# Gated cross-attention and feed-forward on one core: transfer order, filler count, and two orders of work in the opening stage

## The diff under test

The context moves ahead of the query weights on its queue; the fillers go from eight to nine; two of the four pieces of W0 are made before VectorE's wait for the folded values, not behind it; and the lo pass of the first four accumulators of the first half runs accumulator by accumulator, with the signal after each.

```diff
-WARM_UP = 8
+WARM_UP = 9
@@ block.sync
+            sp.dma_start(ctx_small_sb[:], ctx_small).then_inc(ctx_in, 16)
             sp.dma_start(wq_sb[:], wq).then_inc(wq_in, 16)
-            sp.dma_start(ctx_small_sb[:], ctx_small).then_inc(ctx_in, 16)
             sp.dma_start(wvT_sb[:], wvT).then_inc(wv_in, 16)
@@ block.vector
             softmax_max(0, [0])
+            dve.wait_ge(k0_in, 16)
+            subtract_W0(0, 0)
+            subtract_W0(1, 0)
             dve.wait_ge(wfc_in, 16)
             evacuate_V2(0)
             scale_step = value_scale(0, [0])
-            dve.wait_ge(k0_in, 16)
-            subtract_W0(0, 0)
-            subtract_W0(1, 0)
             residual(0, [0], scale_step)
@@ block.tensor, mlp, part == 0
-                    for i, ready in enumerate((first_hi_done, first_lo_done)):
-                        for k in range(KD):
-                            pe.wait_ge(W0_done, k + 1)
-                            pe.wait_ge(ready, k + 1)
-                            for m in range(NF):
-                                last = nc.tensor.matmul(hid[m][:, 0:width], W0[:, k, m * P:(m + 1) * P],
-                                                        nT[i][:, k, tokens], start=(k == 0 and i == 0),
-                                                        stop=(k == KD - 1 and i == 1))
-                                if k == KD - 1 and i == 1:
-                                    last.then_inc(hidden_mm, 1)
+                    for k in range(KD):
+                        pe.wait_ge(W0_done, k + 1)
+                        pe.wait_ge(first_hi_done, k + 1)
+                        for m in range(NF):
+                            nc.tensor.matmul(hid[m][:, 0:width], W0[:, k, m * P:(m + 1) * P], nT[0][:, k, tokens],
+                                             start=(k == 0), stop=False)
+                    pe.wait_ge(first_lo_done, KD)
+                    for m in range(NF):
+                        first_layer(m, 1, tokens, width).then_inc(hidden_mm, 1)
                     pe.wait_ge(W0_done, 2 * KD)
```

## The computation

```python
x = x + tanh(g_xattn) * attention(layernorm(x), ctx, mask)
#   q = h @ Wq.T + bq;  k, v = split(ctx @ Wk.T + bk)
#   softmax(q @ k.T, masked) @ v @ Wfc.T + bfc
h = layernorm(x)
h = s0 * concat([h, -h]) @ sign(k0);  h = 2 * relu(h)
h = s1 * h @ sign(k1);                h = 2 * relu(h)
x = x + tanh(g_ffn) * (s2 * h @ sign(k2))
```

## Where the time went without the edit

| | before |
|---|---|
| median time | 206.94 us |
| profiled execution, its own time / its span | 208.66 / 206.8 us |
| PE, DVE, ACT, POOL busy | 199.2, 106.7, 64.5, 16.6 us |
| PE busy in 0:32 us of the span | 27.50 us |
| PE busy in 32:64, 64:96, 96:128, 128:160, 160:192 us | 31.70, then 32.00 each |
| granted clock in every stretch | 1.00 |
| `wkT` (256 KB): issued, us to landing | 0.73, 3.7 |
| `wq` (256 KB): issued, us to landing | 0.74, 3.5 |
| `ctx_small` (179 KB): issued, us to landing | 1.17, 4.1 |
| `wvT` (256 KB): issued, us to landing | 1.65, 5.5 |
| `k0` (512 KB): issued, us to landing | 3.13, 7.7 |
| DVE L533 to L538 on `wq_sb` (sum, mean, subtraction) | 4.28 to 5.94 |
| PE L751, the product that reads `wqc`, starts | 8.60 |
| DVE L522, `V` from `hid`, starts | 14.57 (1.33 idle before) |

### One profiled run, no edit

The page is one execution under the profiler, slowest core; times in us unless marked ns, Lnnn a source line. Parts: engine busy times, 40 slices in busy tenths (PEclk is TensorE's granted clock), DMA queues, the critical chain, the costliest instruction groups (busy, mean ns, idle before and its releaser), DMA issues.

```text
span 206.8 us, 3107 instructions
## 1 busy us (share of the span) xinstructions
PE 199.2 (96%) x1244; PEld 130.4 (63%) x1244; DVE 106.7 (52%) x298; ACT 64.5 (31%) x160; POOL 16.6 (8%) x37
## 2 busy tenths in 40 slices
PE   6997899999999999999999999999999999999994
PEld 2986687898988747455449656455458644444483
DVE  2548783939767588318335388218425481212131
ACT  2265623225614262321213263231122361212110
POOL 1601992000000000000000000000000000000000
PEclk9999999999999999999999999999999999999999
DMA  6999100000000020000000100000000200000002
GB/s 188 347 415 408 77 0 2 3 0 3 0 0 3 18 85 0 3 0 0 0 0 3 62 40 3 0 0 0 0 2 3 101 0 3 0 0 0 0 29 76
DMA packets 3758, 9.69 MB, mean 47 GB/s; under 512 B 416, under 2 KB 1056, under 8 KB 3744
## 3 DMA queue, kind: packets, MB, share of 16 engines
q1 hardware_dynamic: 3312, 8.57, 11.0%
q10 hardware_dynamic: 432, 0.92, 1.2%
HBM read 7.39 MB, written 2.10 MB: 46 GB/s over the span
## 4 chain that ended last, share of the span: by engine, by line
PE 88%; DVE 5%; DMA 2%; ACT 2%; issue 1%; SPq 0%; DVEq 0%
PE hid L654 51%; PE hid L618 12%; PE aux L713 10%; PE hid L713 3%; PE aux L599 3%; DMA ctx_small_sb<-ctx_small 2%; PE hid L721 2%; PE aux L576 2%; PE aux L611 2%; DVE h_lo L492 1%; PE aux L721 1%; PE hid L751 1%; PE aux L591 1%; PE hid L636 1%; ACT h_hi L325 1%
## 5 line engine op out<-in xcount | busy, mean ns | idle before, releaser
L492 DVE SCALAR_TENSOR_TENSOR h_lo<-hid,h_hi 128x512 f16<-128x512 f32 (+1 forms) x80 | 46.0, 583 | 66.4 <-ACT h_hi L325 66.0
L325 ACT ACTIVATE h_hi<-hid 128x512 f16<-128x512 f32 (+1 forms) x80 | 40.0, 511 | 102.4 <-PE hid L654 73.7
L654 PE MATMUL hid<-h_hi,W 128*128 128x512 f16 (+1 forms) x320 | 67.4, 337 | 0.4 <-DVE h_lo L492 0.3
L654 PE MATMUL hid<-h_lo,W 128*128 128x512 f16 (+1 forms) x320 | 65.1, 336 | 0.0
L654 PEld LDWEIGHTS hid<-h_hi,W 128*128 128x128 f16 x320 | 31.8, 100 | 23.5 <-DVE h_lo L492 1.5
L654 PEld LDWEIGHTS hid<-h_lo,W 128*128 128x128 f16 x320 | 31.3, 98 | 23.7
L618 PE MATMUL hid<-nT_hi,W 128*128 128x512 f16 (+1 forms) x72 | 18.9, 343 | 0.7 <-DVE h_lo L492 0.7
L618 PE MATMUL hid<-nT_lo,W 128*128 128x512 f16 (+1 forms) x72 | 18.9, 344 | 0.0
L713 PE MATMUL aux<-W,h_lo 128*128 128x256 f16 x96 | 12.4, 273 | 0.0
L713 PE MATMUL aux<-W,h_hi 128*128 128x256 f16 x96 | 12.4, 273 | 0.0
L516 DVE SCALAR_TENSOR_TENSOR x_sb<-aux,out_scale,x_sb 128x256 f32<-128x256 f32 x12 | 5.3, 480 | 12.3 <-PE aux L713 12.3
(11 more groups left out here) (100 smaller groups left out, 141.6 us busy)
## 6 DMA issues: line engine op xcount, KB each, us to landing
k_sb<-k SPq DMA_DIRECT2D x3, 512.0 KB, 8.5
xT_sb<-xT SPq DMA_DIRECT2D x3, 512.0 KB, 12.4
x_sb<-x SPq DMA_DIRECT2D x3, 512.0 KB, 11.8
out<-x_sb SPq DMA_DIRECT2D x3, 512.0 KB, 2.7
xT_sb<-xT SPq DMA_DIRECT2D x2, 256.0 KB, 6.8
out<-x_sb SPq DMA_DIRECT2D x4, 128.0 KB, 1.9
wfc_bfc_sb<-wfc_bfc ACTq DMA_DIRECT2D x1, 384.0 KB, 6.3
wkT_sb<-wkT ACTq DMA_DIRECT2D x1, 256.0 KB, 3.7
```

Of the source, the lines that this page charges most:

```text
L325: nc.scalar.activation(hi[:, n % KH, tokens], hid[n % NF][:, 0:width], ACT.Relu).then_inc(hi_done, 1)
L492: V.scalar_tensor_tensor(lo[:, n % KH, tokens], hid[n % NF][:, 0:width], 0.0, hi[:, n % KH, tokens], ALU.max, ALU.subtract).then_inc(lo_do ...
L654: return nc.tensor.matmul(hid[m % NF][:, 0:width], W1[:, m // NF, k, m % NF * P:(m % NF + 1) * P], h1[i][:, k, tokens], start=(k == 0 and ...
```

## On the chip

The edit hardly moved the run time (-0.37%).

| | before | after |
|---|---|---|
| median time, 20 executions each, interleaved | 207.08 us | 206.74 us |
| lowest and highest | 206.88, 208.70 | 206.50, 207.25 |
| profiled execution, its own time / its span | 208.66 / 206.8 us | 206.50 / 204.7 us |

The ratio compares the means, 207.57 and 206.81 us. It is 0.9963, with a 95% interval of 0.9946 to 0.9980: about 0.77 us less, clear of noise and well within 1%.

What follows compares the result with a forecast made beforehand. TensorE was taken as the bound nearly everywhere (199.2 of 206.8 us busy), the change acting in the first 26 us. Gains of 0.3 + 0.55 + 0.33 = 1.2 us from 206.94 gave 205.75, predicted as 205.8 us, range 205.2 to 206.7.

Steps and rivals of the forecast that it cites:

- The start: Ahead of the key product: context landing by about 4.9 us and nine fillers let it start at about 5.05, gaining 0.3 us.
- The strongest rival: At the start: value weights land 1.4 us later than 7.15, TensorE waits for them, and the kernel takes about 207.5 us.
- The query weights: At the start: they land about 1 us later; VectorE's work on them ends near 7.0 us, before the product at 8.3.
- The weight pieces: In the middle: two subtractions of 1.28 us fit VectorE's idle gap; the residual then waits for the values, gaining about 0.55 us.
- The lo pass: In the first layer: the first accumulator is complete after the second lo matmul instead of the fifth, 0.33 us earlier.
- so whatever it takes out of that chain shifts the rest: Savings in the serial chain of the first 26 us move everything behind it earlier, and nothing behind it gets shorter.

## Afterwards

### Why the prediction was right in the main and where it was wrong

**The main cause.** The measured gain of 0.77 us (ratio 0.9963) is mostly a thing that the prediction did not see. With eight fillers and the context second, TensorE stood idle for 0.58 us between the fillers and the first product. In the profiled execution it then went on at half rate: a weight load took 337 ns instead of 188 ns until about 10.4 us, though TensorE was busy without a pause from 5.36 us on. In the traces of the other kernels the rate had risen by 7.5 us at the latest. The profiled execution took 208.66 us and belongs to an upper group at about 208.3 us, while the other executions took about 206.94; nine of 20, and 14 of 35 in a second series (one of them with a granted clock of 0.992), lay in the upper group. That the half rate makes the difference shows in the trace with nine fillers alone, which is at full rate by 5.3 us: GpSimd's first piece starts there 1.67 us earlier, the span is 1.7 us shorter, and the execution took 206.93 us, 1.73 less than the profiled one of before. The mean of the 20 was 207.57 us and that of their lower group 206.96, so 0.6 us of the mean gain is the end of this. Two parts of the change each end it. With nine fillers alone eleven of twelve executions lay at 206.78 to 207.05 us. With the context first and only eight fillers eleven of twelve lay at 206.38 to 206.95. Each of these two kernels had one longer execution, with a granted clock of 0.99 instead of 1.00; what that is stays open.

So the long half rate appeared only where eight fillers and the gap of 0.58 us came together. That the gap by itself is the cause is not shown. With nine fillers gaps were left, 0.18, 0.35 and 0.70 us in the traces of three kernels, and none of their 24 executions fell into an upper group. Both remedies shorten the idle time and also give TensorE more work up to about 5.4 us, and no run separates the two. Nor does a closed gap alone bring the rate up early: with no gap ahead of it the key product once ran at half rate to its end, until about 7.2 us. How the chip decides stays open.

The Trainium skill, on "TensorE: Matmul & The Clock Gate", Part 1, says that a monitor of how busy the engine was sets the array to 1.2 or 2.4 GHz, and that the point at which the rate rises varies from run to run of the same kernel. The traces agree with both: the loads took 337 or 188 ns, and the rate had risen by 5.4 us in one trace and only near 10.4 us in another. No run here shows the monitor itself.

**The start: predicted 0.3 us gained, measured about 0.3 us lost.** The key product itself began as forecast, at 5.00 us (5.05 predicted). The step that failed is that the rest of the start would move with it. The durations of the products were taken from a trace at half rate, where the key product ended only behind the landing of the value weights (7.15 us). At full rate it ends over a microsecond sooner, and TensorE waits for the value weights, 0.98 us in the profile after and 0.66 us with the old order of transfers and nine fillers. The key product is then not on the path. The strongest rival named this wait, but had the value weights land 1.4 us later (207.5 us in all); the product behind them began only 0.14 us later with the context first than with the query weights first (7.34 against 7.20). Putting the query weights back ahead of the context took the changed kernel from 206.74 to 206.44 us.

The query weights were mis-sized as well. They were to land about 1 us later and be worked by about 7.0 us, ahead of the product that reads them. They landed 1.6 us later and were worked by 7.40 us, and VectorE copied the keys only behind that. The first half of the keys was done at 7.69, and the product that reads them started at 7.97, 0.63 us behind the value product as in the kernel with the query weights first. So nothing was lost there in the profile after, but little was left in hand. In the kernel with the context first and the old lo pass they landed 1.9 us later than before the change, the first half of the keys was done at 8.05, and the product started at 8.19, 0.73 us behind the value product: 0.1 us late. How the 0.3 us of the medians divide between the value weights and this stays open.

**The weight pieces: predicted 0.55 us, measured 0.48 us.** This step was right in mechanism and nearly in size. The two pieces ran in VectorE's wait, `k0` had landed before, and the residual then waited for the values. The profile shows 0.49 us from the second value product to the second residual tile (0.67 us instead of 1.16). The kernel with the pieces moved, the new lo pass, nine fillers and the old transfer order took 206.44 us, and with nine fillers alone 206.92. The pieces were not run alone; that the 0.48 us are theirs rests on the lo pass being worth nothing, as follows.

**The lo pass: predicted 0.33 us, measured nothing.** The 0.33 us were there where they were expected (0.31 us in the wait behind the first four accumulators), but the step "so whatever it takes out of that chain shifts the rest" failed. The softmax of the next half does not follow TensorE there; it follows GpSimd, which makes pieces of the second layer's weights and starts ahead of this lo pass. VectorE's operations on 128 x 2 elements ended in step with GpSimd's weight pieces, 8.36 to 8.40 us behind the first of them in six traces, from which it was 186.8 us to the end of the span in all six, whichever the lo pass. The gain became a longer wait for the probabilities (0.53 us instead of 0.22). With the old lo pass the changed kernel took 206.72 us, the same as with the new one (206.74). With GpSimd's eight pieces of the second half of W1, the second layer's weights, left out (the second layer then read the first half twice) and with the query weights first, the new lo pass was worth 0.35 us (205.63 against 205.98), and the small operations took 0.16 us instead of 0.72.

The Trainium skill, in the "GPSIMD Engine Reference", section 1, says that GpSimd shares its SBUF interfaces with VectorE, with contention for VectorE's instructions that have two SBUF inputs or run in a two-port mode. The traces agree: the operations with two such inputs went from 0.16 to 0.72 us, while the one on scores, which has one of its inputs in PSUM, took 0.30 us with GpSimd busy and idle.

**The sum.** Against the lower group of before, 206.94 us, the parts are: fillers 0, weight pieces -0.48, lo pass 0, context first +0.3. That makes about 206.76 us, against 206.74 measured; since the parts are differences between these same kernels, that they add up is no test of them. The forecast of 205.8 us was too low by two of its three terms; that the kernel would be faster, and by less than 1%, was right. By the ratio the time is 206.94 x 0.9963 = 206.2 us, inside the range of 205.2 to 206.7; the plain median of 206.74 lies just above it. That the ratio puts the time inside is luck in good part: it owes most to the end of the half rate, which was no part of the forecast.

### What to carry to other kernels

Before a sum is built on a trace, compare the duration of one instruction form with the same form elsewhere in it, and the profiled execution's time with the spread of all of them: a profile taken at half rate has its waits in other places than the median execution. Keep TensorE busy from its first filler until its rate has risen: here eight fillers and a gap of 0.58 us went with a loss of about 1.4 us (208.3 against 206.9) in two of five executions, and one filler more ended it. A gain early in a chain counts only up to the next place that waits for another engine, so look for small VectorE operations that end in step with GpSimd's.

### What the runs showed of the hardware that was not expected

- The column of the granted clock read 1.00 in every stretch of a trace in which float32 weight loads took 337 ns until about 10.4 us and 190 ns afterwards. Here the durations told the rate, and the column did not.
- A VectorE operation on 128 x 2 elements with both inputs in SBUF took 0.72 us beside GpSimd's pieces of 0.76 us and 0.16 us without them; three of them in a row ended about 0.75 us apart, as GpSimd's pieces did.
- Of 66 executions of the kernel before in all series, 40 took 206.80 to 207.13 us and 26 took 207.90 us or more, and none lay between. Only one of the 26, the longest with 211.52 us, is known to have had a lower granted clock (0.992).
- With the query weights ahead of the context, the value weights behind both landed 5.4 to 5.6 us after their issue in five traces; with the smaller context first, 5.5 to 5.8 us in three. With the context first the executions of a kernel spread over 0.47 to 0.75 us; with the query weights first over 0.09 to 0.34 us (executions of the upper group and of a lower granted clock left out).
